# Keeping the normalised sums of a graph convolution in their PSUM bank until beta is added

**Trace summary.** The page is one execution under the profiler, slowest core; times in us unless marked ns, Lnnn a source line. Parts: engine busy times, 40 slices in busy tenths (PEclk is TensorE's granted clock), DMA queues, the critical chain, the costliest instruction groups (busy, mean ns, idle before and its releaser), DMA issues. The chain is left out here.

```text
span 9779.1 us, 222136 instructions
## 1 busy us (share of the span) xinstructions
PE 7252.6 (74%) x44330; PEld 5837.3 (60%) x44330; DVE 6645.6 (68%) x13723; ACT 4186.5 (43%) x19384; POOL 6723.2 (69%) x6618
## 2 busy tenths in 40 slices
PE   2777777776677777777657777777647999999993
PEld 1555555554455555555456666666536988888982
DVE  4787777877777777877766666666664555555556
ACT  0445555454345555545323333333313555555552
POOL 4777777775477777777277777777505777777770
PEclk7999999998899999999789998888857999999996
DMA  4444444443344444444366666666425655565652
GB/s 122 126 125 127 124 125 126 125 126 88 107 126 126 125 125 126 126 125 125 92 188 184 182 185 183 182 183 182 137 77 121 140 136 136 136 139 136 139 135 81
DMA packets 1712372, 1319.86 MB, mean 135 GB/s; under 512 B 623557, under 2 KB 1489166, under 8 KB 1711480
## 3 DMA queue, kind: packets, MB, share of 16 engines
q1 hardware_dynamic: 1471910, 772.17, 29.1%
q0 software_dynamic: 237088, 539.87, 21.1%
q10 hardware_dynamic: 2610, 1.32, 0.1%
HBM read 1252.35 MB, written 60.09 MB: 134 GB/s over the span
## 5 line engine op out<-in xcount | busy, mean ns | idle before, releaser
L546 POOL DMA_INDIRECT conv_gath<-b,conv_idx x3232 | 3356.4, 1039 | 1175.4 <-issue 963.5
L906 POOL DMA_INDIRECT gat_gath<-g,gat_idx x1616 | 1607.7, 995 | 792.8 <-issue 496.7
L906 POOL DMA_INDIRECT attn_gath<-kv,attn_idx x1616 | 1635.2, 1012 | 675.5 <-issue 492.1
L621 ACT ACTIVATE acc<-conv_sums,acc 128x1 f32 x3232 | 846.5, 262 | 1494.7 <-PE conv_sums L582 1158.2
L571 PE MATMUL conv_z<-conv_gath,ident 128*128 128x512 f32 x1616 | 893.9, 635 | 625.6 <-DMA conv_gath<-b,conv_idx 616.6
L582 PEld LDWEIGHTS conv_sums<-conv_hot,conv_m 128*128 128x128 f32 x6464 | 878.6, 208 | 708.3 <-ACT acc L623 484.0
L582 PE MATMUL conv_sums<-conv_hot,conv_m 128*128 128x128 f32 x6464 | 926.3, 296 | 477.4 <-ACT conv_m L635 425.2
L568 PEld LDWEIGHTS conv_z<-conv_win,conv_hotT 128*128 128x128 f32 x6464 | 925.8, 206 | 467.6 <-issue 442.3
L670 DVE TENSOR_REDUCE conv_var<-conv_sq 128x32 f32<-128x512 f32 x808 | 549.6, 680 | 828.7 <-ACT conv_sq L612 807.9
L1028 ACT COPY small<-attn_smalls 40x127 f32 x1616 | 417.4, 258 | 1411.7 <-PE attn_smalls L977 1355.8
L563 PE MATMUL conv_z<-conv_wblock,conv_ea 128*128 128x512 f32 x1616 | 953.9, 676 | 34.7 <-DMA conv_n<-in_n_b 28.2
(11 more groups left out here) (358 smaller groups left out, 15404.4 us busy)
## 6 DMA issues: line engine op xcount, KB each, us to landing
conv_win<-a SPq DMA_DIRECT2D x3232, 64.0 KB
conv_places<-places SPq DMA_DIRECT2D x202, 512.0 KB
attn_win<-q SPq DMA_DIRECT2D x1616, 64.0 KB
gat_xeT<-in_xeT SPq DMA_DIRECT2D x404, 256.0 KB
conv_gath<-b,conv_idx POOLq DMA_INDIRECT x3232
attn_places<-places SPq DMA_DIRECT2D x101, 512.0 KB
gat_places<-places SPq DMA_DIRECT2D x404, 128.0 KB
attn_gath<-kv,attn_idx POOLq DMA_INDIRECT x1616
```

Of the source, the lines that this page charges most:

```text
L546: pool.indirect_dma_start(gath[:, b.c * BQ + k, t, :], None, b_table, bass.IndirectOffsetOnAxis(ap=idx[:, b.c, k * QT + t:k * QT + t + 1], ...
L621: act.activation(acc[:, bass.ds(n0, 1)], sums[so][:, t * P:t * P + 1], ACT.Identity, bias=acc[:, bass.ds(n0, 1)]).then_inc(added, 1)
L906: pool.indirect_dma_start(gath[:, b.c * BQ + k, t, :], None, table, bass.IndirectOffsetOnAxis(ap=idx[:, b.c, k * QT + t:k * QT + t + 1], a ...
```

**Starting point.**

| | before |
|---|---|
| profiled execution's own time | 9780.98 us |
| its span in the trace | 9779.1 us |
| PE (TensorE matmul) busy | 7252.6 us (74%) |
| DVE (VectorE) busy | 6645.6 us (68%) |
| POOL (GpSimd) busy | 6723.2 us (69%) |
| ACT (ScalarE) busy | 4186.5 us (43%) |
| mean granted TensorE clock, share of full speed | 0.893 |
| L546 gathers of the convolutions, x3232 | 3356.4 us, 1039 ns each |
| L635 Silu, x808 | 513.1 us, 635 ns each |
| L670 variance, x808 | 549.6 us, 680 ns each |
| L722 shift, x808 | 557.3 us, 690 ns each |

**Computes.**

```python
def group_norm(x, gamma, beta, num_groups=8, eps=1e-05):
    xr = x.reshape(n, num_groups, c // num_groups)
    mu = xr.mean(-1, keepdims=True)
    var = ((xr - mu) ** 2).mean(-1, keepdims=True)
    xn = (xr - mu) * jax.lax.rsqrt(var + eps)
    return xn.reshape(n, c) * gamma + beta

def mesh_conv(x, src, dst, ea, w1, b1, g, bt, w2, b2):
    m = jnp.concatenate([x[dst], x[src], ea], axis=-1) @ w1 + b1
    m = jax.nn.silu(group_norm(m, g, bt))
    m = m @ w2 + b2
    out = jax.ops.segment_sum(m, dst, num_segments=n)
    cnt = jax.ops.segment_sum(jnp.ones((dst.shape[0],), m.dtype), dst, num_segments=n)
    return out / jnp.clip(cnt, 1.0)[:, None]
```

**Patch.**

`normalize` and `scale` now write their result in place in the PSUM bank of the sums instead of in `u`; `shift` reads that bank and writes `u`, which has four buffers instead of two. The wait for Silu to be done with a buffer moves from `normalize` (two quads back) to `shift` (four quads back). TensorE starts on a bank again once `shift` has read it (`u_ready`), no longer once `normalize` has (`normed`).

```diff
@@ -481,7 +481,7 @@
         sq = st.sb("sq", [P, 2, QE])
         var, tmp = st.sb("var", [P, TB * H0]), st.sb("tmp", [P, TB * H0])
         rstd = st.sb("rstd", [P, RB, TB * H0])
-        u = st.sb("u", [P, 2, QE])
+        u = st.sb("u", [P, BQ, QE])
         m = st.sb("m", [P, BQ, QE])
         z = [st.ps(f"z{n}", [P, QE]) for n in range(ZQ)]
         sums = [st.ps(f"sums{n}", [P, QE]) for n in range(SQ)]
@@ -559,7 +559,7 @@
                 s6, s4, s12 = (b.c * BQ + k) % PQ, k, b.c * BQ + k
                 zb = z[s12 % ZQ]
                 pe.wait_ge(meta_landed[b.c], (b.q + 1) * META)
-                done(pe, normed, b.quad(k) - ZQ + 1)
+                done(pe, u_ready, b.quad(k) - ZQ + 1)
                 nc.tensor.matmul(zb[:, :], ea[:, b.c, :], wblock[:, k * QT:(k + 1) * QT, :].rearrange("p t f -> p (t f)"),
                                  start=True, stop=False, skip_group_check=True)
                 pe.wait_ge(win_landed[s4], (b.i + 1) * QT * 16)
@@ -632,7 +632,7 @@
                     g = b.quad(k)
                     done(act, u_ready, g + 1)
                     done(act, sums_ready, g - BQ + 1)
-                    act.activation(m[:, k, :], u[:, k % 2, :], ACT.Silu).then_inc(m_ready, 1)
+                    act.activation(m[:, k, :], u[:, k, :], ACT.Silu).then_inc(m_ready, 1)
                     if nxt and k + 1 < BQ:
                         square(nxt, k + 1)
                     elif after:
@@ -704,22 +704,22 @@
                   .then_inc(hot_ready, 1)
 
             def normalize(b, k):
-                done(dve, m_ready, b.quad(k) - 2 + 1)
                 done(dve, newton, (b.i + 1) * NEWTON)
                 r = rstd[:, b.c, k * QT * H0:(k + 1) * QT * H0].unsqueeze(2)
-                nc.vector.tensor_tensor(u[:, k % 2, :].rearrange("p (g w) -> p g w", w=D0),
-                                        z[(b.c * BQ + k) % ZQ][:, :].rearrange("p (g w) -> p g w", w=D0),
-                                        bc(r, [P, QT * H0, D0]), ALU.mult).then_inc(normed, 1)
+                zg = z[(b.c * BQ + k) % ZQ][:, :].rearrange("p (g w) -> p g w", w=D0)
+                nc.vector.tensor_tensor(zg, zg, bc(r, [P, QT * H0, D0]), ALU.mult).then_inc(normed, 1)
 
             def scale(b, k):
                 done(dve, normed, b.quad(k) + 1)
-                ut = u[:, k % 2, :].rearrange("p (t f) -> p t f", f=P)
-                nc.vector.tensor_tensor(ut, ut, bc(gamma.unsqueeze(1), [P, QT, P]), ALU.mult).then_inc(scaled, 1)
+                zt = z[(b.c * BQ + k) % ZQ][:, :].rearrange("p (t f) -> p t f", f=P)
+                nc.vector.tensor_tensor(zt, zt, bc(gamma.unsqueeze(1), [P, QT, P]), ALU.mult).then_inc(scaled, 1)
 
             def shift(b, k):
                 done(dve, scaled, b.quad(k) + 1)
-                ut = u[:, k % 2, :].rearrange("p (t f) -> p t f", f=P)
-                nc.vector.tensor_tensor(ut, ut, bc(beta.unsqueeze(1), [P, QT, P]), ALU.add).then_inc(u_ready, 1)
+                done(dve, m_ready, b.quad(k) - BQ + 1)
+                nc.vector.tensor_tensor(u[:, k, :].rearrange("p (t f) -> p t f", f=P),
+                                        z[(b.c * BQ + k) % ZQ][:, :].rearrange("p (t f) -> p t f", f=P),
+                                        bc(beta.unsqueeze(1), [P, QT, P]), ALU.add).then_inc(u_ready, 1)
 
             def step(b, nxt, after):
```

**Predicted.** GpSimd's gathers were taken to bound both convolutions. Of 0.9 us per batch of 16 gathers that could be saved, 0.65 us was counted, times 202 batches: 130 us less, predicted 9650 us, range 9575 to 9750.

**Effect.** The kernel now needs 1.7% less time.

The changed kernel takes 9616.77 us (median of 8 runs, 9604.78 to 9622.32) against 9783.81 us of the kernel before (8 runs, 9775.02 to 9792.72): a ratio of 0.9828, interval 0.9817 to 0.9839, 167 us less.

The account below looks back on a forecast made before the run.

Parts of the forecast that it names:

- That the gathers set the pace before: GpSimd in both convolutions: gathers issued one every 1.337 us with a fixed 0.30 us gap, almost nothing waited for.
- The mechanism, read off two gathers: VectorE's second SBUF read holds up a GpSimd gather until the instruction ends: 1.30 us under the product, 0.94 under the normalisation.
- The size of the gathers' gain: Excess over 3232 gathers about 290 us; product and shift hold about two thirds, so some 190 us could go.
- That instructions stay near 0.69 us with PSUM operands: VectorE instructions moved to one-PSUM-one-SBUF forms should themselves stay near 0.69 us.
- What the later release of the bank takes back: PSUM bank held until the shift ends, 1.9 us later, leaving TensorE 0.6 us: 0.65 of 0.9 us per batch counted.
- The way to be slower: Loop from variance through shift to next quad's sums exceeds 21.4 us per batch; at 21.6 us, 9825 us; chance 0.08.

**Why the prediction was right, and which terms were off.**

**Main cause.** The change made the kernel faster by 167 us (9784 to 9617 us) because the gamma product and the beta addition on VectorE no longer read two SBUF tensors. Such an instruction holds up a GpSimd gather that starts under it until it ends (a gather that started 0.19 us into a product took 1.30 us in place of 0.94), and in the convolutions the gathers set the pace: 3232 of them in series, with almost nothing between but a fixed 0.30 us. Their busy time fell by 189 us, from 1039 to 980 ns each. With all of the change kept except that the numbers lie in SBUF again, the gathers were back at 1039 ns and the kernel at 9794 us; with the product alone reading PSUM, the gathers took 1006 ns and the kernel 9690 us.

**That the gathers set the pace before: right.** With one gather of four left out, the kernel before took 9186 us, 595 us less. Its TensorE had waited 155 us for gathered rows in 1100 us of trace.

**The mechanism, read off two gathers: right.** The prediction compared a gather that started under a product (1.30 us) with one that started under a normalisation, which reads PSUM and SBUF (0.94 us). The whole trace says the same: before, 894 gathers started under product or shift and lost 150 us; after, 635 did and lost 2.6 us. The Trainium skill states this rule in "SBUF — State Buffer", section "Who interferes with whom": a VectorE instruction with two SBUF inputs contends with a GpSimd instruction that reads SBUF, and one with at most one SBUF input, outside VectorE's two-port modes, does not. This trace agrees for product, shift and normalisation, with 0.36 us lost in the one case and none in the other; that a gather counts among the instructions that are held up is shown here by these numbers. The transposed one-hot, which reads one SBUF tensor and a column of scalars, held gathers up as well (10.4 us in all before); whether it ran in such a mode no run shows. And "until the instruction ends" is too short for some: 41 gathers of 1.97 us were held through four instructions in a row that each read two SBUF tensors, and these cost 42 us of the 318. The prediction named only gathers of 1.3 to 1.4 us.

**The size of the gathers' gain: right, in part by luck.** The prediction had about 290 us of excess over undisturbed gathers, of which product and shift would hold two thirds, 190 us; measured by gather, it was 318 us of excess, and 189 us went. The split behind that number was not as assumed. Product and shift held only 150 us of the 318, a little under half, and 148 us of it went. Another 36 us came from the one-hot, which nobody touched, and some 5 us from smaller steps. The one-hot's part is that of the 41 long gathers: they were there before, and now that the gathers fall at other points of VectorE's work there are none. Nothing in the prediction foresaw that; without it the gathers would have given back some 153 us (an estimate, 189 less 36).

**That instructions stay near 0.69 us with PSUM operands: right.** The shift measured 689 ns (690 before), the product 692 (694), the normalisation 688 (679).

**What the later release of the bank takes back: right in kind, too large in size.** The prediction read from one quad that TensorE had 0.6 us of slack left, and cut the gain from 0.9 to 0.65 us per batch of 16 gathers. So it took back some 50 us and came to 130 us; measured, 22 us of the gathers' 189 us were lost on the way to the end. A batch went from 21.43 and 21.56 us in the two convolutions to 20.56 and 20.68 us from gather to gather, 0.88 us less, and 202 times 0.88 is 178 us. About 10 us of that went to the tails of the two convolutions: the last identity matmul starts 11.7 us after the start of the last gather instead of 5.4 us, and the last copy ends 37 us behind that gather instead of 32. This is the mis-sized term: 28 of the 37 us between the 130 us foretold and the 167 us measured; the other 9 us are that the gathers gave back 189 us where 0.9 us per batch makes some 180. One quad's wait was taken for the slack of the loop. Its true length shows where gathers are taken off the bound: with one of four left out, the kernel before repeats a batch in 18.5 to 18.7 us and the changed kernel in 20.5 to 21.0 us. Between the two the release moved from the normalisation to the shift, and that makes most of it: with the numbers in SBUF and a quarter of the gathers left out, 9186 us with the bank free after the normalisation, 9434 us after the product, 9582 us after the shift; 9609 us with PSUM operands.

**The way to be slower: it had the right loop, and the loop closed under the bound.** It was said that a loop longer than 21.4 us per batch through variance, shift and the next quad's sums would make the kernel slower. The loop closed at 20.5 to 21.0 us (with a quarter of the gathers left out), beside 20.6 us that 16 gathers and their gaps now take. So the change took the kernel from one bound to the next: after it, leaving out a quarter of the gathers brings at most some 8 us (9609 against 9617 us), which is within the spread of the runs. In the trace the time from the end of a quad's last gather to its identity matmul, 2.9 us on average before, grows during each convolution to between 10 and 11 us. TensorE, which waited for gathers before, waits for the shift instead, 134 us before the first matmul of a quad in 1100 us.

Not tried: whether something is left to gain in the changed kernel from a PSUM bank that comes free earlier. The convolution uses eight banks, six for these sums and two for the sums over nodes.

**What to carry to other kernels.**

When GpSimd issues gathers back to back and none of its gaps is a wait, look at the spread of single gathers (here 0.94 to 1.97 us) and at what VectorE was doing when the long ones started; moving one operand of those VectorE instructions to PSUM cost next to nothing in their own time here (692 ns for 694 in the product) and can free the gathers. Sum the excess by instruction over the whole trace before giving a share to each: two gathers show the mechanism, not the split. Before holding a PSUM bank longer, take load away in a trial from the engine that sets the pace (here a quarter of GpSimd's gathers) to see how long the loop through the bank is: one quad's wait is not its slack. A gain measured at the end may stop at the next bound, and the same trial says how far off that is.

**What the runs showed of the hardware that was not expected.**

An instruction that was not changed became less costly: under the one-hot (two SBUF inputs, 0.68 us) 358 gathers lost 138.6 us before and 441 gathers lost 102.2 us after. The difference is a hold that runs on. When VectorE instructions with two SBUF inputs follow each other with records that overlap, a gather caught near the end of the first can wait for the last: of 81 gathers before that started 0.14 to 0.15 us before the end of a one-hot with Newton's small multiply behind it, 41 waited through that multiply, the next one-hot and the next Newton step, 1.03 us over 0.94 each, and 39 were let in at its end, less than 0.03 us over. Nor does a hold always run on: 117 gathers that started under the second of the two one-hots were let in at its end, with the Newton step behind it already begun. What decides this, the traces do not show.

It can go the other way: with the product alone reading PSUM, gathers that started under Newton's small multiply lost 29.6 us where they had lost 2.3 us. Of these, 24.8 us fell to 28 gathers that waited on through the one-hot and the step behind it.
